# A graph layer with routed experts on one core: expert matrices kept in SBUF and copied per job by ScalarE, 7 gathered tiles a unit in the second pass

### What is the reference?

```python
xn = layernorm(x)
nm = segment_sum(xn[src], dst) / max(degree, 1)          # mean over the neighbours
g  = relu(concat([xn, nm]) @ gnn_W + gnn_b);  g = g / max(norm(g), 1e-12)
q, k, v = split(xn @ Wqkv)                               # 8 heads of 32
q = softmax(q, heads' features) * 32**-0.5;  k = softmax(k, nodes)
m = layernorm((q @ (k.T @ v)) @ Wout) * gamma            # linear attention
x = x + g + m
t = layernorm(x)                                         # tokens of the experts
top-2 of 8 experts by softmax(t @ router_w.T), weights normed to 1
x = x + t + sum over the two: weight * (gelu(t @ w1[e] + b1[e]) @ w2[e] + b2[e])
```

### Which lines change?

The expert pack in memory is gone. At the start of the main steps SyncE loads all sixteen matrices once, one per step, into 64 KB of each SBUF partition where the f16 row halves stood before (`load_expert`), and the b1 columns. In each tick ScalarE reads the job's expert number into a register and copies the job's w1 and then the w2 of the job before it from there into one of two buffers each (`find_expert`, `copy_first`, `copy_second`), 512 columns of f32 a copy, and `gelu` takes its bias from a register address too. SyncE loads only the b2 row (4 buffers instead of 5) and the tokens (3 buffers instead of 4) per job. Token rows and the tables of the routing move to other places in SBUF; 8 pairs of tokens are kept instead of 9. The second pass takes 7 gathered tiles a unit, so 49 tiles move to the main steps, where gathers now end at step 175 instead of 139. The cohorts are (12, 12, 12, 10, 3) instead of (14, 14, 12, 6, 3), still 133 jobs; the first job's tick is in step 67 instead of 77, and ticks after the last pair (step 200 and on) are 42 instead of 27.

```diff
-B1_TILES, B2_TILES = 7, 8
+B1_TILES, B2_TILES = 7, 7
-W_BUFS, T_BUFS, AHEAD = 5, 4, 2
+W_BUFS, T_BUFS, B2_BUFS, AHEAD = 2, 3, 4, 2
-TOKEN_RING, TOKEN_PAIRS = 18, 9
+TOKEN_RING, TOKEN_PAIRS = 16, 8
-COHORTS = (14, 14, 12, 6, 3)
+COHORTS = (12, 12, 12, 10, 3)
...
+        weights = arena[:, 0:EXPERTS * EXPERT_COLS]
...
-                if 2 <= b < 2 + 2 * EXPERTS:
-                    pack_expert((b - 2) // 2, b % 2, (w1, w2)[b % 2])
...
+            def load_expert(n):
+                e, second = divmod(n, 2)
+                to = weights[:, e * EXPERT_COLS + second * KC * D:e * EXPERT_COLS + (second + 1) * KC * D]
+                sp.dma_start(halves(to), (w1, w2)[second][e].rearrange("(k p) h -> p k h", p=P)
+                             ).then_inc(experts_landed, 16)
...
                 e = sp.value_load(owner[0:1, n:n + 1], min_val=0, max_val=EXPERTS - 1)
-                wait(sp, expert_filled, n - W_BUFS + 1)
-                sp.dma_start(w_bufs[n % W_BUFS], pack[bass.ds(e * P, P), :]).then_inc(w_landed[n % W_BUFS], 16)
-                sp.dma_start(b2_bufs[n % W_BUFS], b2[bass.ds(e, 1), :]).then_inc(w_landed[n % W_BUFS], 16)
+                wait(sp, expert_filled, n - B2_BUFS + 1)
+                sp.dma_start(b2_bufs[n % B2_BUFS], b2[bass.ds(e, 1), :]).then_inc(b2_landed[n % B2_BUFS], 16)
                 wait(sp, sent_turned, n - T_BUFS + 1)
...
+            sp.dma_start(b1_cols, b1t).then_inc(experts_landed, 16)
+            for k, st in enumerate(STEPS):
+                if k < 2 * EXPERTS:
+                    load_expert(k)
...
-                pe.wait_ge(w_landed[n % W_BUFS], n // W_BUFS * 32 + 32)
+                pe.wait_ge(w1_copied, n + 1)
...
                 wait(pe, y_copied, n - 1)
+                pe.wait_ge(w2_copied, n + 1)
...
+            def find_expert(n):
+                for g, first in enumerate(JOB_FIRST):
+                    if n == first:
+                        act.wait_ge(owners_made, g + 1)
+                        stand_alone(act, passed)
+                if n == 0:
+                    act.wait_ge(experts_landed, 16 * (2 * EXPERTS + 1))
+                    stand_alone(act, passed)
+                job_expert[n] = act.value_load(owner[0:1, n:n + 1], min_val=0, max_val=EXPERTS - 1)
+
+            def copy_first(n):
+                wait(act, hidden_filled, n - 1)
+                act.activation(w1_bufs[n % 2], weights[:, bass.ds(job_expert[n] * EXPERT_COLS, KC * D)],
+                               ACT.Copy).then_inc(w1_copied, 1)
+
+            def copy_second(n):
+                wait(act, expert_filled, n - 1)
+                act.activation(w2_bufs[n % 2], weights[:, bass.ds(job_expert[n] * EXPERT_COLS + KC * D, KC * D)],
+                               ACT.Copy).then_inc(w2_copied, 1)
...
                 for j in range(KC):
                     ins = act.activation(halves(act_h[n % 2])[:, j, :], hidden[0][:, j * P:(j + 1) * P],
-                                         ACT.Gelu, bias=b1_of[n % W_BUFS][:, j:j + 1])
+                                         ACT.Gelu, bias=b1_cols[:, bass.ds(job_expert[n] * KC + j, 1)])
...
                 if 1 <= n <= JOBS:
                     gelu(n - 1)
+                if n < JOBS:
+                    find_expert(n)
+                    copy_first(n)
+                if 1 <= n <= JOBS:
+                    copy_second(n - 1)
                 if n >= 2:
                     copy_answer(n - 2)
                     store_answer(n - 2)
```

123 lines of the change are left out of this document (60 added, 63 removed).

### Where does the old version spend its time?

How to read it: one execution, slowest core, us unless ns; L and a number is a source line. 1 busy time by engine, 2 the same in 40 slices (tenths; PEclk the granted TensorE clock), 3 DMA queues, 4 the chain that set the end, 5 groups by cost and what they waited for, 6 DMA issues and landing times.

```text
span 2004.2 us, 32355 instructions
## 1 busy us (share of the span) xinstructions
PE 1586.1 (79%) x10026; PEld 1232.5 (61%) x10026; DVE 1087.0 (54%) x3833; ACT 639.3 (32%) x1669; POOL 1157.1 (58%) x1154
## 2 busy tenths in 40 slices
PE   2488888899889989888985677629995689878775
PEld 2266666666658978877883455427774567656553
DVE  9655555555557767666651488816672457321211
ACT  5533333333334434333330000013331233423321
POOL 2477766766647777777777766574463304241421
PEclk9999999999999999999996677759997789977876
DMA  6689875666644444444444455458876778877874
GB/s 211 204 224 234 225 192 185 201 186 201 184 138 128 126 123 124 124 117 122 122 123 140 126 156 155 132 172 278 283 250 196 231 243 283 289 253 217 268 246 143
DMA packets 226558, 378.57 MB, mean 189 GB/s; under 512 B 34123, under 2 KB 153336, under 8 KB 226392
## 3 DMA queue, kind: packets, MB, share of 16 engines
q1 hardware_dynamic: 152376, 209.17, 33.0%
q0 software_dynamic: 54864, 149.89, 26.3%
q10 hardware_dynamic: 19152, 17.44, 2.5%
HBM read 283.72 MB, written 96.85 MB: 190 GB/s over the span
## 4 chain that ended last, share of the span: by engine, by line
PE 45%; DMA 14%; POOL 14%; DVE 11%; issue 8%; SPq 4%; ACT 3%; DVEq 0%; POOLq 0%; ACTq 0%
POOL sb_ring L796 10%; PE ps_zone L923 6%; PE ps_zone L921 5%; DMA out<-sb_arena 4%; PE ps_proj L985 4%; PE ps_hidden L992 4%; POOL sent_tokens L829 4%; PE ps_zone L876 4%; PE ps_expert L909 3%; PE ps_zone L878 3%; DMA sb_ring<-xn_table,sb_idx 3%; PE ps_hidden L1116 3%; PE ps_expert L1126 2%; PE ps_turned L885 2%; DMA out<-sb_w_out 2%
## 5 line engine op out<-in xcount | busy, mean ns | idle before, releaser
L796 POOL DMA_INDIRECT sb_ring<-xn_table,sb_idx x947 | 954.3, 1008 | 457.4 <-issue 320.9
L1535 DVE TENSOR_TENSOR sb_lo_onehot<-sb_iota,sb_lo_pairs 128x256 f16<-128x256 f16 x616 | 176.9, 287 | 319.3 <-PE ps_expert L909 218.0
L923 PE MATMUL ps_zone<-sb_arena,sb_adjacency 128*121 128x257 f16 x1372 | 334.0, 275 | 0.0
L921 PE MATMUL ps_zone<-sb_arena,sb_adjacency 128*121 128x256 f16 x1372 | 332.9, 274 | 0.0
L876 PE MATMUL ps_zone<-sb_ring,sb_onehot 128*128 128x256 f16 x947 | 246.9, 291 | 80.5 <-DMA sb_ring<-xn_table,sb_idx 55.2
L1535 DVE TENSOR_TENSOR sb_key_onehot<-sb_iota_key,sb_rel 128x528 f16<-128x528 f16 (+1 forms) x616 | 266.2, 432 | 0.0
L878 PE MATMUL ps_zone<-sb_ring,sb_onehot 128*128 128x257 f16 x947 | 248.5, 293 | 0.0
L1219 ACT ACTIVATE sb_adjacency<-ps_expert 128x264 f16<-128x264 f32 (+1 forms) x410 | 168.4, 421 | 220.3 <-PE ps_expert L909 217.9
L921 PEld LDWEIGHTS ps_zone<-sb_arena,sb_adjacency 128*121 128x121 f16 x1372 | 186.6, 136 | 14.6 <-issue 5.3
L923 PEld LDWEIGHTS ps_zone<-sb_arena,sb_adjacency 128*121 128x121 f16 x1372 | 185.8, 135 | 6.5 <-issue 6.5
L876 PEld LDWEIGHTS ps_zone<-sb_ring,sb_onehot 128*128 128x128 f16 x947 | 98.5, 104 | 144.3 <-DMA sb_ring<-xn_table,sb_idx 83.5
(11 more groups left out here) (216 smaller groups left out, 2868.8 us busy)
## 6 DMA issues: line engine op xcount, KB each, us to landing
sb_adjacency<-expert_pack SPq DMA_DIRECT2D x54, 513.0 KB
sb_key_onehot<-expert_pack SPq DMA_DIRECT2D x53, 513.0 KB
sb_stage<-sent_tokens SPq DMA_DIRECT2D x133, 128.0 KB
answers<-sb_stage ACTq DMA_DIRECT2D x133, 128.0 KB
sent_tokens<-sb_zeros SPq DMA_DIRECT2D x42, 384.0 KB
sb_ring<-xn_table,sb_idx POOLq DMA_INDIRECT x947, 3.3
sb_w_kv<-expert_pack SPq DMA_DIRECT2D x26, 513.0 KB
keys_values<-sb_stage SPq DMA_DIRECT2D x49, 256.0 KB
```

The lines of the kernel that those rows point to most:

```text
L796: pool.indirect_dma_start(ring3[:, place, 0:2 * D], None, table, bass.IndirectOffsetOnAxis(tile_idx, 0)).then_inc(signal, 16)
L921: pe.matmul(set_sum[0:SET_ROWS, 0:D], adj3[:, h, :], rows16[:, h, 0:D], start=h == 0, stop=False, skip_group_check=True)
L923: mm = pe.matmul(set_sum[0:SET_ROWS, 0:D + 1], adj3[:, h, :], rows16[:, h, D:2 * D + 1], start=False, stop=h == BLOCKS - 1, skip_group_che ...
L1535: return dve.tensor_tensor(to.rearrange("p t (c two) -> p t c two", two=2), numbers.rearrange("p (c two) -> p c two", two=2).unsqueeze(1). ...
```

### What were the times without the change?

| | |
|---|---|
| three timed runs | 2021.34, 2028.33, 2029.49 us, median 2028.33 |
| profiled execution | 2005.99 us, span 2004.2 us |
| busy: PE, DVE, ACT, POOL | 1586, 1087, 639, 1157 us |
| mean granted TensorE clock | 0.897 of full speed |
| DMA | 378.6 MB, 189 GB/s |
| loads of the expert pack | 133 of 513 KB |

### What happened to the run time?

Run time went down by 5.0%.

The changed kernel takes 1926.42 us (median of four executions, 1919.23 to 1930.47) where the kernel before takes 2027.10 (2021.34 to 2029.49): ratio 0.9504, 95% interval 0.9469 to 0.9538, or 101 us less. The prediction was 1978 with a range from 1938 to 2048. The direction was right; the size lies outside the range. The profiled execution took 1922.39 us, its span 1920.6.

The account below looks back on a forecast made before the run. It took GpSimd's gathers to bound the second pass and SyncE's finishing rounds mostly to idle TensorE later. Terms -47 - 21 + 43 + 18 - 56 + 10 = -53, rounded to -50, gave 1956, plus 22: 1978 us, range 1938 to 2048.

Parts of the forecast that it names:

- Second pass: Second pass with 7 gathers a unit: it ends in 465 us, a little above GpSimd's own pace, -47 us.
- First job earlier: Stretch before the first job: GpSimd has 4 scatters and 14 gathers less to issue, -21 us (bounds -10 and -23).
- Together +43: TensorE from first job to end: 63 more tiles at 0.584 us, +37, and more pairs of blocks beside jobs, +6.
- Cohort waits, +18: Second and third cohorts: scatters stand between gathers, 20 us of wait for each, +18 us (bounds 0 and +40).
- What leaves the queues, -56: SyncE's queue without 68 MB of weights: 49 finishing rounds 100 us shorter, of which idle time gives -56 us.
- ScalarE, +10: ScalarE's copies and owner read: jobs running alone, some 20, go from 2.75 to 3.2 us, +10 us.
- rival B: ScalarE becomes the bound of the jobs, as owner read and copies don't overlap: +37 us, 2065 us; chance 0.15.
- The transfer to the median: From the profiled execution to the timed median: the same 22 us loss is added to 1956, giving 1978 us.
- C: Steps 100 to 175: moved gathers stand among GpSimd's scatters and fetches, gain given back, about even, 2027 us; chance 0.15.
- D: Waits vanish wholly, jobs alone stay under 3 us, the second pass reaches 443 us: -90, 1938 us; chance 0.15.
- landings of 2.2 us: Sign in the finishing rounds: result stores land in about 2.2 us, where the median was 3.9.
- rounds of 4.4: Sign at SyncE: a block's finishing round takes 4.4 us instead of 6.45.

Follow-up runs that it names:

- e3: Kernel before with both 7 gathered tiles a unit in the second pass and the new cohorts, weights still loaded at each job; 1972.11 us, ratio 0.9736.
- e1: Kernel before with 7 instead of 8 gathered tiles a unit in the second pass and nothing else; 1981.99 us, ratio 0.9785.
- e2: Kernel before with cohorts of (12, 12, 12, 10, 3) blocks and nothing else; 2001.05 us, ratio 0.9895.
- e10: Changed kernel without ScalarE's copies, products taking the kept matrices of expert n modulo 8, owners still read; 1915.04 us, ratio 0.9472.
- e6: Changed kernel with an unneeded 512 KB transfer a job issued by ScalarE into its own queue; 2007.61 us, ratio 0.9872.
- e8: Changed kernel where ScalarE copies both matrices of each job a second time, to a place nobody reads; 1968.79 us, ratio 0.9683.
- e14: e3 with four sets of end buffers instead of three; 1896.46 us, ratio 0.9375.
- e5: Changed kernel with an unneeded 512 KB transfer a job in SyncE's queue, right before the job's tokens; 2077.78 us, ratio 1.0230.

### Why was the prediction wrong, step by step?

**Second pass: right.** Forecast -47, measured -43 from the first to the last product (462 for 505; 455 in e3, 454 in e1). GpSimd's gathers set the unit, as the earlier trace rows said: 328 of them at 1.105 us each and 95 us of issue fill 457 of the 462 us. Its wait for TensorE was to grow and did not (26.6 us for 31.3).

```profile
L800 POOL DMA_INDIRECT sb_ring<-xn_table,sb_idx x328 | 362.6, 1105 | 121.3 <-issue 94.8 <-PE ps_zone L882 26.6
```

**First job earlier: right in kind.** Forecast -21, measured -28 (207 for 235), which is beyond the bound of -23: the cohorts alone gave -25 (e2). Where the rest comes from was not tried.

**"Together +43", TensorE from the first job to the end: the step that failed first.** It priced a gathered tile at 0.291 + 0.293 us, the durations of its two products. A product's duration is not the time that it takes from its neighbour. In the kernel before, in order of time (start, us):

```profile
1404.42 0.28 PE L876 MATMUL ps_zone<-sb_ring,sb_onehot 128*128 128x256 f16 x1
1404.54 0.27 PE L878 MATMUL ps_zone<-sb_ring,sb_onehot 128*128 128x257 f16 x1
1404.65 0.28 PE L876 MATMUL ps_zone<-sb_ring,sb_onehot 128*128 128x256 f16 x1
1404.77 0.28 PE L878 MATMUL ps_zone<-sb_ring,sb_onehot 128*128 128x257 f16 x1
1404.88 0.27 PE L876 MATMUL ps_zone<-sb_ring,sb_onehot 128*128 128x256 f16 x1
1404.99 0.27 PE L878 MATMUL ps_zone<-sb_ring,sb_onehot 128*128 128x257 f16 x1
```

Each lasts 0.28 us, and the next starts 0.115 us after it, while the first is still on its way. A tile in such a row takes 0.23 us of TensorE, and e1's 49 tiles took 0.22 each. For 63 tiles that is 14.5 us instead of 37; with the pairs' products, priced the same way, the term should have been under 20, and TensorE's busy time grew by 23 (554 for 531, e3). The sum of all lines' busy times in this stretch is 635 us where TensorE was busy 531: that gap shows in the profile before anything is run. The distance is not the price in every place: in the second pass 49 tiles less took 22 to 24 us off TensorE's busy time (444 to between 420 and 422), nearly 0.5 each, while its granted clock rose from 0.95 to 0.97; no run has the two apart. The Trainium skill, VectorE: DVE Perf Modes, section The TRN2 errata, lists a product at 6 cycles more than its columns at 2.4 GHz, by which 256 columns are an estimated 0.109 us; the 0.115 here is close to it, and the prediction didn't use it.

**Cohort waits, +18: nearly right, but other waits fell.** The waits that it named came, at the second and the third cohort (TensorE, us in total, times, longest, in 1400 to 1450 and 1585 to 1625 us of the changed kernel):

```profile
PE ps_hidden L1109 <- DMA sb_stage<-sent_tokens: 15.4, 1, 15.4
...
PE ps_hidden L1109 <- DMA sb_stage<-sent_tokens: 19.2, 1, 19.2
```

In e3 they are 17.0 and 21.5 us, where it had put 20 for each. The kernel before paid 22.7 at its second cohort and next to nothing at its third (1690 to 1712 us, around its first turn at 1701):

```profile
PE ps_hidden L1105 <- DMA sb_stage<-sent_tokens: 2.4, 3, 1.4
```

That is 14 us more at the two cohorts in e3. But its other waits for tokens became shorter, which the sum didn't have, so with both edits TensorE's idle time grew by 11 us (145 for 134, e3); with the cohorts alone by 1. So this term and the one before, 61 us on paper, were 34 (699 for 665): 23 of busy time for 43, and 11 of idle time for 18.

**What leaves the queues, -56, and ScalarE, +10: right in sum.** -46 forecast, -49 in the profiled stretch (650 for 699), -47 in the ratios. That the sum fits is in part luck, for its parts were others. The landing fell to 2.6 us, not 2.2, and only 35 of the 49 rounds waited for a store, so SyncE's store waits fell by 37 us (119 to 82), where the 49 rounds were to be 100 us shorter. "Only idle time can go" was the rule, and idle time gave 23 us (145 to 122); the other 27 came from TensorE's busy time, 554 to 528 for the same 3008 products, as its granted clock went from 0.83 to 0.89. By the clock records of the two traces 150 us of the busy time lay at the lower level, 1.2 GHz, in e3 and 81 in the changed kernel; taken at half, these 69 us are 35, so the clock is enough for all of the 27. e10 puts ScalarE's copies at some 6 us, within noise of the +10. The clock also moves where SyncE's waits go or grow: 0.91 to 0.92 with four end buffers, 0.82 in e6. Both levels, 1.2 and 2.4 GHz, are mixed in these means; that TensorE's own waits lower it fits most rows, though e8 has 139 us idle at 0.88 and e3 145 at 0.83, and it was not tried by itself: why the clock is higher stays open.

ScalarE's part came as forecast, instruction by instruction. A job alone, as in the earlier trace rows, in the changed kernel:

```profile
1855.13 0.38 ACT L1308 ACTIVATE sb_stage<-ps_hidden 128x256 f32<-128x256 f32 x1 [0.46 <-ACT sb_stage L1344]
1855.41 0.62 ACT L1337 ACTIVATE sb_stage<-ps_hidden,sb_small 128x128 f32<-128x128 f32 x2
1856.10 0.63 ACT L1325 ACTIVATE sb_key_onehot<-sb_arena 128x512 f32 x1
1856.64 0.61 ACT L1330 ACTIVATE sb_key_onehot<-sb_arena 128x512 f32 x1
1857.16 0.36 ACT L1344 ACTIVATE sb_stage<-ps_expert 128x256 f32<-128x256 f32 x1
1857.55 0.33 ACTq L1350 DMA_DIRECT2D answers<-sb_stage  x1
1857.98 0.38 ACT L1308 ACTIVATE sb_stage<-ps_hidden 128x256 f32<-128x256 f32 x1 [0.46 <-ACT sb_stage L1344]
```

2.85 us a job, 3.08 for the next, where 3.1 to 3.2 was forecast; the copies are 0.63 and 0.61 us for 0.61, and the owner reads (ns) shorter than the cheap price of 460 ns, so rival B had no ground:

```profile
L1321 ACTq TENSOR_LOAD <-sb_adjacency x133: 272/286/776, 1270.7 to 1894.4; - x133
```

**The transfer to the median: 17 us.** The sum was made against one profiled execution of 2005.99 us, and 22 us were added because the timed runs were that much slower. All other kernels' profiled runs lay within about 13 us of their medians, that of the changed kernel 4 below its own (1922.39, 1926.42). Profile against profile the change is worth 84 us, median against median 101: an unusually quick execution had been taken as the base (the quickest of the 32 timed ones of this kernel took 2014.38), and its distance to the median was carried over as if the change would keep it.

**Rivals.** C (gathers given back) fell: e1 kept 45 of the pass's 51 us. D came nearest with 1938, but not by its own conditions: the pass was 462 us and not 443, 103.9 us of token waits were left, and the tiles were cheaper, which none of its terms had. Of the signs that the prediction named, landings of 2.2 us (2.6), rounds of 4.4 (5.8 and 4.6) and token waits under 100 us in all (103.9) were missed as well. In the 52 us between forecast and result, 27 are the moved products and cohort waits (20 and 7), 17 the transfer, 7 the first job; pass, weights and roundings are the small rest. The moved products are the largest part.

**What the prediction saw and didn't follow.** Its first paragraph names the finishing round, in which SyncE stands until a result store lands, as what TensorE waits for. It then took only a shorter landing from it. One buffer more takes the wait itself away: 81 us off the kernel before, more than tiles and cohorts or the kept weights gave, and with it gone the kept weights are worth 19 us. So of the 47 us that they gave, 28 (12 to 44 by the intervals) were that wait; what the other 19 are was not tried. The median token load, too, landed in 2.3 us for 4.7 in e3. The Trainium skill, Perfetto Trace Analysis, section Optimization Strategy, says that the same gap repeating on the engine that should be saturated can mean too few buffers; TensorE's 43 waits for tokens before, with 35 store waits of SyncE beside them, agree.

### What carries over to other kernels?

Price a product that is moved into a row of others by the distance between starts, not by its duration, and compare the sum of the lines' busy times with the engine's busy time first: where the sum is larger, durations overlap. Where a queue's engine stands in front of a transfer that it waits for only because a buffer is reused, try one buffer more before making the transfer faster, and expect whatever else relieves the queue to be worth less afterwards. Carry a forecast to the median by the ratio or the difference of medians seen for several executions, not by the distance of one profiled run.

### What was not expected of the hardware?

- A 128x256 f16 product is 0.28 us long in the trace and follows the one before it after 0.115 us.
- An owner read takes a median of 286 ns on ScalarE, 302 on TensorE and 462 on SyncE (430/462/967 there), from the same kind of place.
- 512 KB a job that nobody waits for cost 75 us from ScalarE's queue and 147 from SyncE's, with the same bytes in all.
- The same 3008 products kept TensorE busy between 508 us (clock 0.91, e14) and 614 (0.79, e5).
